# Two gradient products of a vision tower's first stage joined into one with 128 moving columns

## What was changed

The transposed Z1 and Z0 get one buffer ZT, in which the two lie side by side for each tile: Z0 in columns 0 to 63, Z1 in 64 to 127. The products x'Z1 (g_2) and x'Z0 (g_0) become one of 128 moving columns that writes slots 1 and 2 of the gradient bank. The third product reads its Z1 from ZT. ScalarE's copies now write 64-column pieces. In ORDER the two g_2 steps are gone, one fill stands after the second transpose of Z0, and dx of half 0 has two fills instead of three.

```diff
-        hT, xc, xt, sq, xn, s0, q0, s1, q1, dd, tha, Z1, Z0, s0T, Z1T, Z0T = (two(n) for n in (
-            "hT xc xt sq xn s0 q0 s1 q1 dd tha Z1 Z0 s0T Z1T Z0T".split()))
+        hT, xc, xt, sq, xn, s0, q0, s1, q1, dd, tha, Z1, Z0, s0T = (two(n) for n in (
+            "hT xc xt sq xn s0 q0 s1 q1 dd tha Z1 Z0 s0T".split()))
+        ZT = sb("ZT", [128, 2, NT, 2, D], at=a)
...
-                            act.copy(dst[:, c, :], Bk[c][bank][:, :]).then_inc(s[name], 1)
+                            act.copy(dst(c), Bk[c][bank][:, :].rearrange("p (t f) -> p t f", f=D)).then_inc(s[name], 1)
...
-                        tail_copy("TZ1", Z1T, 1, "Z1T", "g1")
-                        tail_copy("TZ0", Z0T, 0, "Z0T", "g0")
+                        tail_copy("TZ1", lambda c: ZT[:, c, :, 1, :], 1, "Z1T", "g1")
+                        tail_copy("TZ0", lambda c: ZT[:, c, :, 0, :], 0, "Z0T", "g0")
...
-                        tail_copy("Ts0", s0T, 0, "s0T", "g1")
+                        tail_copy("Ts0", lambda c: s0T[:, c, :].rearrange("p (t f) -> p t f", f=D), 0, "s0T", "g1")
...
-                        dve.wait_ge(s["g2"], kt.n[1])
...
-                        dve.wait_ge(s["g2"], old)
...
-                    def grad(c, slot, lhs, rhs, name, exchanged=False):
+                    def grad(c, slots, lhs, rhs, name):
                         for b in range(BLK):
                             for g in range(G):
                                 at = b * 128 + g * D
-                                of = b * 128 + (G - 1 - g if exchanged else g) * D
-                                last = pe.matmul(GB[g * D:(g + 1) * D, slot, :], lhs[:, c, at:at + D], rhs[:, c, of:of + D],
+                                last = pe.matmul(GB[g * D:(g + 1) * D, slots, :], lhs[:, c, at:at + D], rhs(b, g),
                                                  start=(c == 0 and b == 0), stop=(c == 1 and b == BLK - 1))
                         last.then_inc(s[name], 1)
 
-                    def g_2(c):
+                    def g_0(c):
                         pe.wait_ge(s["Z1T"], kt.n[c])
+                        pe.wait_ge(s["Z0T"], kt.n[c])
                         pe.wait_ge(s["gacc"], kt.one)
-                        grad(c, 2, xt, Z1T, "g2", exchanged=c == 1)
-
-                    def g_0(c):
-                        pe.wait_ge(s["Z0T"], kt.n[c])
-                        grad(c, 1, xt, Z0T, "g0", exchanged=c == 1)
+                        grad(c, slice(1, 3), xt, lambda b, g: ZT[:, c, b * G + (G - 1 - g if c else g), :, :], "g0")
 
                     def g_1(c):
                         pe.wait_ge(s["s0T"], kt.n[c])
-                        grad(c, 0, s0T, Z1T, "g1")
+                        grad(c, slice(0, 1), s0T, lambda b, g: ZT[:, c, b * G + g, 1, :], "g1")
...
-ORDER = [("t_h", 0, 0), ("t_z1", 0, 0), ("t_h", 1, 0), ("t_z1", 1, 0), ("t_z0", 0, 0), ("g_2", 0, 0), ("t_z0", 1, 0), ("g_2", 1, 0),
+ORDER = [("t_h", 0, 0), ("t_z1", 0, 0), ("t_h", 1, 0), ("t_z1", 1, 0), ("t_z0", 0, 0), ("t_z0", 1, 1),
          ("g_0", 0, 0), ("t_s0", 0, 0), ("g_0", 1, 0), ("t_s0", 1, 4), ("t_x", 0, 0), ("g_1", 0, 0), ("t_x", 1, 0), ("g_1", 1, 0),
-         ("a_", 1, 0), ("z_0", 1, 1), ("z_1", 1, 1), ("z_1s", 0, 0), ("z_1s", 1, 0), ("kv", 1, 5), ("dx", 0, 3), ("dx", 1, 2)]
+         ("a_", 1, 0), ("z_0", 1, 1), ("z_1", 1, 1), ("z_1s", 0, 0), ("z_1s", 1, 0), ("kv", 1, 5), ("dx", 0, 2), ("dx", 1, 2)]
```

More of the change, by code:

```diff
@@ L215, in phase_a @@
         names = ("hT Th Hs msum xc sq vs var rstd xt Tx X kept A tha z0 s0 a0 z1 s1 a1 KV d1 d D p1 q1 Z1 dx p0 q0 E Z0 "
-                 "TZ1 TZ0 Ts0 Z1T Z0T s0T g2 g0 g1 gacc go").split()
+                 "TZ1 TZ0 Ts0 Z1T Z0T s0T g0 g1 gacc go").split()
         s = {n: sem("s_" + n) for n in names}
@@ L435, in _ @@
             def _(pe):
-                for name in "Th Tx A z0 z1 KV dx TZ1 TZ0 Ts0 g2 g0 g1".split():
+                for name in "Th Tx A z0 z1 KV dx TZ1 TZ0 Ts0 g0 g1".split():
                     pe.sem_inc(s[name], 1)
@@ L585, in body @@
                     steps = dict(t_h=t_h, t_x=t_x, a_=a_, z_0=z_0, z_1=z_1, z_1s=z_1s, kv=kv, dx=dx,
-                                 t_z1=t_z1, t_z0=t_z0, t_s0=t_s0, g_2=g_2, g_0=g_0, g_1=g_1)
+                                 t_z1=t_z1, t_z0=t_z0, t_s0=t_s0, g_0=g_0, g_1=g_1)
                     for name, c, n_fills in order:
@@ L598, in _ @@
                 body(None, None, Counts(pe, PAIRS, -1), False)
-TAIL = ("t_z1", "t_z0", "t_s0", "g_2", "g_0", "g_1")
-ORDER = [("t_h", 0, 0), ("t_z1", 0, 0), ("t_h", 1, 0), ("t_z1", 1, 0), ("t_z0", 0, 0), ("g_2", 0, 0), ("t_z0", 1, 0), ("g_2", 1, 0),
+TAIL = ("t_z1", "t_z0", "t_s0", "g_0", "g_1")
+ORDER = [("t_h", 0, 0), ("t_z1", 0, 0), ("t_h", 1, 0), ("t_z1", 1, 0), ("t_z0", 0, 0), ("t_z0", 1, 1),
          ("g_0", 0, 0), ("t_s0", 0, 0), ("g_0", 1, 0), ("t_s0", 1, 4), ("t_x", 0, 0), ("g_1", 0, 0), ("t_x", 1, 0), ("g_1", 1, 0),
-         ("a_", 1, 0), ("z_0", 1, 1), ("z_1", 1, 1), ("z_1s", 0, 0), ("z_1s", 1, 0), ("kv", 1, 5), ("dx", 0, 3), ("dx", 1, 2)]
+         ("a_", 1, 0), ("z_0", 1, 1), ("z_1", 1, 1), ("z_1s", 0, 0), ("z_1s", 1, 0), ("kv", 1, 5), ("dx", 0, 2), ("dx", 1, 2)]
 FIRST_ORDER = [("t_h", 0, 0), ("t_h", 1, 7), ("t_x", 0, 0), ("t_x", 1, 1), ("a_", 1, 0), ("z_0", 1, 1), ("z_1", 1, 0), ("z_1s", 0, 0),
```

## What the kernel has to compute

```python
def _lmm(Ws, bs, x):
    for i in range(2):
        x = x + jax.nn.silu(x @ Ws[i] + bs[i])
    return x

keys, queries, values = x @ Wk, x @ Wq, x @ Wv
alr = (jax.nn.sigmoid(x @ Wlr + blr) * 0.1).reshape(-1)
def loss_fn(params):                       # summed over all 16 * 1024 tokens
    preds = _lmm(*params, keys).reshape(-1, D)
    return jnp.sum(jnp.mean((preds - values.reshape(-1, D)) ** 2, axis=-1) * alr)
gWs, gbs = jax.grad(loss_fn)((Ws, bs))
nWs, nbs = adamw_step(Ws, gWs), adamw_step(bs, gbs)
retrieved = _lmm(nWs, nbs, queries)
```

## Baseline

| | |
|---|---|
| time, median of 3 runs | 944.72 us (941.64 to 946.68) |
| the profiled execution, time / span | 945.67 us / 943.8 us |
| TensorE matmul, busy in the span | 682.0 us (72%) |
| one steady turn of the first stage (206.40 to 238.70 us) | 32.30 us |
| in it: TensorE matmul / VectorE / ScalarE busy | 31.62 / 20.91 / 14.92 us |
| in it: granted clock, DMA engines' mean busy share | 1.00, 0.82 |
| first and last start of a product with s0T or Z (gradient bank) | 80.2 and 310.5 us |

### Its profile

How to read it: one execution, slowest core, us unless ns; L and a number is a source line. 1 busy time by engine, 2 the same in 40 slices (tenths; PEclk the granted TensorE clock), 3 DMA queues, 4 the chain that set the end, 5 groups by cost and what they waited for, 6 DMA issues and landing times. The chain is left out here.

```text
span 943.8 us, 16000 instructions
## 1 busy us (share of the span) xinstructions
PE 682.0 (72%) x4421; PEld 456.0 (48%) x4422; DVE 450.9 (48%) x1033; ACT 318.0 (34%) x563; POOL 417.6 (44%) x435
## 2 busy tenths in 40 slices
PE   2789999999986787778771187778673686666750
PEld 2224434433443455555550176667572575665750
DVE  1155765666575288888886232223221132323220
ACT  0044436354534234444330043333331233333320
POOL 2000000000000007777777357777777277777774
PEclk9999999999997899888885598888977799999895
DMA  9996777967900752222212345555551433434320
GB/s 177 190 184 110 141 126 133 193 128 125 154 0 1 137 122 73 69 77 69 77 68 73 95 135 155 157 160 151 151 149 59 108 102 100 108 96 109 98 71 5
DMA packets 118114, 104.65 MB, mean 111 GB/s; under 512 B 27470, under 2 KB 111893, under 8 KB 118088
## 3 DMA queue, kind: packets, MB, share of 16 engines
q1 hardware_dynamic: 99400, 74.10, 38.9%
q0 software_dynamic: 17888, 30.06, 9.4%
q10 hardware_dynamic: 800, 0.16, 0.2%
HBM read 70.81 MB, written 35.58 MB: 113 GB/s over the span
## 5 line engine op out<-in xcount | busy, mean ns | idle before, releaser
L1189 POOL DMA_INDIRECT routed_rows<-cx x144 | 141.1, 980 | 62.0 <-issue 39.9
L708 POOL DMA_INDIRECT routed_rows<-rows x128 | 128.9, 1007 | 89.0 <-issue 79.9
L1193 POOL DMA_INDIRECT out_dram<-cx x144 | 141.3, 981 | 59.5 <-issue 41.8
L1291 PE MATMUL ct<-cst,cx 128*128 128x128 f32 x288 | 50.9, 303 | 124.0 <-DMA cx<-routed_rows 123.6
L695 POOL MEMSET nW<- 128x256 f32 x1 | 0.3, 312 | 305.7 <-POOLq L237 305.7
L443 PE MATMUL tok<-xb,M 128*64 128x512 f32 x512 | 123.5, 618 | 11.6 <-DMA xb<-in_x_dram 11.6
L1239 DVE TENSOR_TENSOR chid<-cgl,ch 128x512 f32<-128x512 f32 x72 | 49.5, 687 | 134.5 <-ACT cgl L1211 134.5
L1264 PE MATMUL cyp<-w3s,chT 128*128 x576 | 95.6, 317 | 9.8 <-issue 6.0
L1291 PEld LDWEIGHTS ct<-cst,cx 128*128 128x128 f32 x288 | 33.4, 151 | 136.8 <-DMA cx<-routed_rows 136.5
L1264 PEld LDWEIGHTS cyp<-w3s,chT 128*128 128x128 f32 x576 | 80.8, 217 | 24.8 <-issue 24.1
L1231 DVE TENSOR_TENSOR cwy<-cyp,cx 128x256 f32<-128x256 f32 x72 | 30.6, 425 | 130.3 <-PE cyp L1264 130.0
(11 more groups left out here) (206 smaller groups left out, 1133.1 us busy)
## 6 DMA issues: line engine op xcount, KB each, us to landing
cx<-routed_rows SPq DMA_DIRECT2D x288, 98.5 KB, 2.1
xb<-in_x_dram SPq DMA_DIRECT2D x32, 576.0 KB, 9.5
xb<-in_x_dram SPq DMA_DIRECT2D x32, 512.0 KB, 9.4
routed_rows<-pad SPq DMA_DIRECT2D x2, 1674.5 KB, 18.0
routed_rows<-cx POOLq DMA_INDIRECT x144, 2.5
out_dram<-cx POOLq DMA_INDIRECT x144, 2.2
xb<-in_x_dram SPq DMA_DIRECT2D x32, 64.0 KB, 9.4
w<-in_L_ffn_w_dram SPq DMA_DIRECT2D x4, 512.0 KB, 9.6
```

The lines of the kernel that those rows point to most:

```text
L708: pool.indirect_dma_start(out=xs[0], out_offset=bass.IndirectOffsetOnAxis(ap=rows[r][:, t, SLOT:SLOT + 1].bitcast(U32), axis=0), in_=rows[ ...
L1189: pool.indirect_dma_start(out=xs[1], out_offset=bass.IndirectOffsetOnAxis(ap=xt[j][:, t, NEXT:NEXT + 1].bitcast(U32), axis=0), in_=xt[j][: ...
L1193: pool.indirect_dma_start(out=out_rows, out_offset=bass.IndirectOffsetOnAxis(ap=xt[j][:, t, ID:ID + 1].bitcast(U32), axis=0), in_=xt[j][:, ...
L1291: mm = pe.transpose(T1B[:, t * 128:(t + 1) * 128], xt[nxt.j][:, t, 0:2 * D], ident)
```

## Forecast, written ahead of the run

TensorE's order was taken to set the pace of the first stage's steady turns. 5 x 1.3, plus 0.25, less about 0.8, was given as +5.5 us on 944.7: predicted 950.0 us, range 945.0 to 953.5.

## On the chip

Slower: a run takes 0.68% more time than it did.

The changed kernel takes 951.54 us (median of six runs, 949.07 to 952.76) beside 945.05 us for the kernel before (six runs): ratio 1.0068, 95% interval 1.0051 to 1.0084. It is slower by 6.5 us, and the spans of the two profiled executions differ by the same: 950.3 and 943.8 us.

What follows compares the result with a forecast made beforehand.

Steps and rivals of the forecast that it cites:

- five turns x 1.3: First-stage turns whose input lands late: about 1.0 us of wait and 0.25 us net, counted as 1.3 us in each of five.
- 0.25 for one more: The one first-stage turn whose loads were early: 0.25 us slower, with no wait for input.
- 0.8 off in the two turns without fills: First-stage turns without fills: the squares start 0.46 us sooner, about 0.8 us less in the two together.
- a wait for input: TensorE at the moved fill: input needed at about 241.8 us, last load near 243.6; about 1.0 us wait in five turns.
- The joined product saves next to no streaming: Gradient products on TensorE: one of 128 columns taken as about 0.86 us, four old groups weighing the same as two new.
- Net 0.25 us per turn ahead of the normalised transposes: TensorE in each first-stage turn: about 0.6 us of idle goes, a 0.86 us fill moves in, net about +0.25 us.
- 0.6 us of idle off: TensorE: 0.45 us idle before the first gradient group and an issue gap or two of 0.17 us go, about 0.6 us.
- 0.86 us on for the fill: The fill moved ahead of the normalised transposes adds 0.86 us there, by twelve records of 2.79 us.
- its old place was free: Behind dx of half 0 the fill was nearly free: three end at 235.74, VectorE releases the next product at 235.82 us.

## Looking back

### Why the prediction was right, and which of its terms were not

**Forecast and outcome.** Forecast were 950.0 us, with 56% for slower by over 0.5%; measured were 951.54 us, slower by 0.68% (0.51 to 0.84%). The written terms (five turns x 1.3, 0.25 for one more, 0.8 off in the two turns without fills) add up to 5.95 us and not to the 5.5 that the text gives; by them the forecast would have been 950.7 us. In the profiled executions the five turns lost 1.38 us each, the one more 0.23, and the end of the stage gave 0.65 back. The start of the stage (-0.59 us) and the rest of the kernel (+0.6) were not in the sum, and they cancel by luck.

**The main cause, a wait for input, was forecast and is shown.** The moved fill is due some 4 us earlier in the turn than the first fill was before, and the last data for it land only 14 us after SyncE issues the first of their loads (233.97 to 248.13 us). In the changed kernel TensorE waits there in five of the six turns, 6.1 us in all (1.06 to 1.34 us each; the forecast said about 1.0). These turns take 33.5 to 33.8 us; the first, whose data were loaded early, takes 32.53. With the same order but loads that leave out 2 of the 9 slots of the first input half, so that the slowest lands in 9.0 us for 11.7, the wait is gone and every turn takes 32.53 us. Shorter loads in the kernel before leave its turns at 32.29. So about 1.14 us per turn, 5.7 us over five turns, is the late input. The other 1.4 us of the 7.13 that the six steady turns lose are the 0.24 us per turn explained below.

**The joined product saves next to no streaming: right, but its size was not.** The forecast took 0.86 us for a product of 128 columns and said that the two new ones weigh as much as the four old ones 0.52 us apart; these two figures don't give that (1.72 and 2.08 us). Measured from one start to the next, two old groups in a row took 0.52 and 0.56 us, and the joined ones take 0.97 and 1.03 us. TensorE's busy time per turn falls only from 31.61 to 31.36 us, and the turn doesn't follow it.

**Net 0.25 us per turn ahead of the normalised transposes: the size was right, its make-up only by luck.** The forecast took 0.6 us of idle off and put 0.86 us on for the fill. With the order of the change and its input in time, the trace shows that: no idle ahead of the joined product, one fill more, 32.53 us per turn for 32.29. But it is not the join that takes the idle away. With the join alone, and the fill back in its old place, the turn was the same 32.53 us: the first product used to run on Z1 while ScalarE still copied Z0, and the joined one waits for both. The idle ahead of it grew from 0.45 to 0.93 us, and all that follows starts 0.24 us later. The fill then fits into these 0.93 us: the joined product starts 3.94 us into the turn with the join alone, and also with the fill ahead of it and the shorter loads. Read as a price of the join (-0.6 us) and a price of the fill (+0.86), each term is off by about 0.85 us, in opposite directions: the join alone costs 0.24 us and the fill nothing. The step that failed is that the forecast did not ask when Z0 is ready, for which the joined product has to wait; the sum came out because the fill happens to be as long as that wait.

**A fill on the path costs its length, and its old place was free: right.** With the fill behind the last transpose of s0, past the wait for Z0T but still ahead of the normalised transposes, no input was late and the turn still took 33.39 us, 0.86 more. The three fills in the old place ended with VectorE's Z; with two, TensorE idled for 0.94 us before the next product.

**The turns without fills.** Forecast was a gain of about 0.8 us, because ScalarE's squares start 0.46 us sooner. In the profiled executions the part of the stage from there on took 39.92 us after 40.57. Of these 0.65 us, 0.55 lie where the forecast put them: in the turn without fills the normalised transposes come 9.40 or 9.41 us after its start in all four kernels with the joined product and 9.96 us in the two without it, and the squares start 0.53 us sooner. In the turn with a tail alone nothing was gained (9.12 us for 9.11). Behind the normalised transposes this part scattered, so that the whole of it took from 38.35 to 42.13 us, with a granted clock from 1.00 to 0.68 in one of its stretches. The total with the join alone (944.64 us beside 946.03, 95% interval of the ratio 0.9977 to 1.0004) doesn't show the 1.4 us that the join costs in the turns; this gain and that scatter are of the same size.

**TensorE's order.** In the changed kernel the joined product stood behind the waiting fill although its own operands were there. ScalarE's four copies were over at 214.40 us, and 3.94 us into the turn, when it starts in the kernel with the join alone, was 214.15. It started at 215.47, behind the fill that was released at 214.56; the first load of its weights began at 215.04, while the fill still ran. The Trainium skill, "TensorE: Matmul & The Clock Gate", section "Step-by-step: what each phase is for", says that only weight loads are pulled ahead and that the "MATMULs themselves stay in program order"; the trace agrees. So a fill, which is meant to cover idle time, made more of it here when its data were late.

### What to carry to other kernels

Joining two products that share a left side saved 0.25 us of TensorE's busy time in a turn here, and more was lost because the joined one waits for the later of its two operands: look at when each is ready, not only at what is issued. When a piece of filler work is moved to cover a wait, check two things in the trace: that it isn't longer than the wait, and that its own input has landed by then, counting from the event that lets the load start. Judge such a change by the length of the steady turns: where no turn waited for input, it was the same to 0.02 us within each profiled execution, while the totals of the kernel before lay up to 4.3 us apart (942.87 to 947.20).

### What the runs showed of the hardware beyond that

ScalarE's copies into 64-column pieces cost no more than the plain ones. Four in a row took 2.06 us, where two plain ones took 1.08:

```profile
212.34 2.06 ACT L279 COPY ZT<-chain 128x512 f32<-128x512 f32 x4
```

is from the changed kernel, and

```profile
208.60 1.08 ACT L278 COPY Z1T<-chain 128x512 f32<-128x512 f32 x2
```

from the kernel before. And the granted clock over the 9 us behind the same point of the program (the normalised transposes of the turn without fills) was 0.68, 0.81 or 1.00 in the profiled executions of the six kernels, after all of them had run their steady turns at 1.00. TensorE had idled just before that point for 3.04 us in the two kernels with separate products (0.81 and 0.68) and for 2.3 us in the four with the joined one (0.81 twice, 1.00 twice), so this idle stretch alone doesn't settle it. At the lower level (1.2 GHz, granted clock 0.50 from 283.00 to 284.20 us) a group of four transposes there took 1.12 us, at the higher one (2.4 GHz, 1.00) 0.66 us:

```profile
283.06 1.12 PE L474 MATMUL chain<-cst,xt 128*128 128x128 f32 x4
```

is from the kernel before, and

```profile
281.81 0.66 PE L473 MATMUL chain<-cst,xt 128*128 128x128 f32 x4
```

from the one with the join alone. What sets the moment at which the clock falls stays open.
